# Idle products ahead of the last heads' transposes, and one normalisation statistic between two residual additions

## What was changed

On TensorE, 14 idle products are placed between the transposes of head 11 and those of head 12 (`a_turn(AH - 4)`); the wait for the exponentials of pair 6, which used to stand ahead of the following 8 idle products, now stands ahead of these 14. On VectorE, the addition for the second token half is moved behind the first half's `bn_stats`. What is computed does not change.

```diff
+            def residual(t):
+                dve.wait_ge(y_psum, t + 2)
+                nc.vector.tensor_tensor(xs[:, t, :], S[0][:, t, 0:D], xs[:, t, :], op=ALU.add).then_inc(res_sum, 1)
+
             def layer_norm(n):
                 first = steps[0]
                 for t in range(TT):
                     if n:
                         dve.wait_ge(res_sum, TT * (n - 1) + t + 1)
                     mark(nc.vector.bn_stats(stats[:, t, :], xs[:, t, :]))
+                    if n == 2 and t == 0:
+                        residual(1)
                 for t in range(TT):
                     dve.wait_ge(vstep, first + t + 1)
                     mark(nc.vector.bn_aggr(mv[:, t, :], stats[:, t, :]))
...
-            def residual(n):
-                for t in range(TT):
-                    dve.wait_ge(y_psum, n + t)
-                    nc.vector.tensor_tensor(xs[:, t, :], S[0][:, t, 0:D], xs[:, t, :], op=ALU.add).then_inc(res_sum, 1)
-
...
-            residual(2)
+            residual(0)
             layer_norm(2)
...
+            pe.wait_ge(aexp_ready, 8 * (AH // 2 - 1))
+            idle(S[0][:, 0], 14)
             a_turn(AH - 4)
-            pe.wait_ge(aexp_ready, 8 * (AH // 2 - 1))
             idle(S[0][:, 0], 8)
             a_turn(AH - 3)
             a_outputs(AH // 4 - 2)
```

## The program it belongs to

```python
x = x + xattn(_layernorm(x), ctx_1024, ...)
x = x + attn(_layernorm(x), ...)        # the change: its last heads, and this addition
x = x + ffn(_layernorm(x), ...)         # the change: the statistics of this norm

def attn(x):                            # q, k1, k2, v: 16 heads of 16
    attn_exp = softmax(causal(q @ k1.T * SCALE))
    attn_noise = softmax(causal(q @ k2.T * SCALE))
    attn = attn_exp - sigmoid(lambda_logit) * attn_noise
    attn = attn / maximum(sum(abs(attn)), 1e-6)
    return (attn @ v) @ Wo.T

def _layernorm(x, eps=1e-5):
    return (x - mean(x)) / sqrt(var(x) + eps)
```

## Where the time went without the edit

| what | value |
|---|---|
| median of 3 executions | 517.71 us (516.53 to 517.82) |
| profiled execution, own time | 517.87 us |
| its span in the profile | 516.0 us |
| TensorE matmul busy | 495.0 us (96%) |
| VectorE busy | 356.0 us (69%) |
| ScalarE busy | 289.6 us (56%) |
| GpSimd busy | 322.0 us (62%) |
| chain that ended last: TensorE, VectorE | 82%, 10% |

### One profiled run, no edit

The page is one execution under the profiler, slowest core; times in us unless marked ns, Lnnn a source line. Parts: engine busy times, 40 slices in busy tenths (PEclk is TensorE's granted clock), DMA queues, the critical chain, the costliest instruction groups (busy, mean ns, idle before and its releaser), DMA issues.

```text
span 516.0 us, 7237 instructions
## 1 busy us (share of the span) xinstructions
PE 495.0 (96%) x2567; PEld 325.8 (63%) x2567; DVE 356.0 (69%) x582; ACT 289.6 (56%) x496; POOL 322.0 (62%) x213
## 2 busy tenths in 40 slices
PE   7999999999999999999999999999999687999997
PEld 5878765555654655655546555565568444789997
DVE  3488795877776888867988851532465999436886
ACT  1767844453458664557765545353666887144552
POOL 2423444788788999988999988675696320002552
PEclk9999999999999999999999999999999677999999
DMA  6222002000000000000000434000076000015200
GB/s 224 83 81 82 2 1 93 1 0 2 0 2 0 1 1 1 0 0 2 0 2 1 164 122 204 0 0 2 1 259 230 2 1 1 0 45 176 93 21 22
DMA packets 16268, 24.79 MB, mean 48 GB/s; under 512 B 1639, under 2 KB 12521, under 8 KB 15849
## 3 DMA queue, kind: packets, MB, share of 16 engines
q1 hardware_dynamic: 16232, 24.34, 14.1%
HBM read 24.01 MB, written 0.33 MB: 47 GB/s over the span
## 4 chain that ended last, share of the span: by engine, by line
PE 82%; DVE 10%; POOL 3%; ACT 3%; issue 2%; DMA 1%; DVEq 0%; POOLq 0%; ACTq 0%
PE ACC L1252 21%; PE S L1241 12%; PE S L1242 11%; PE ACC L1498 6%; PE S L1463 5%; PE MX L1138 5%; PE S L1179 3%; PE S L1191 3%; PE MX L1156 3%; DVE mpart L821 2%; DVE at L1015 2%; DVE negmax L999 2%; PE S L1107 2%; PE S L1344 1%; POOL w1l L489 1%
## 5 line engine op out<-in xcount | busy, mean ns | idle before, releaser
L452 POOL TENSOR_TENSOR sum_p<-sum_p,probs 128x512 f32<-128x512 f32 (+1 forms) x123 | 219.9, 1788 | 42.9 <-ACT probs L603 29.0
L603 ACT ACTIVATE probs<-S 128x1024 f32<-128x1024 f32 x128 | 128.8, 1025 | 119.8 <-PE S L1242 110.4
L1252 PE MATMUL ACC<-probs,V 128*64 128x512 f32 x512 | 117.6, 599 | 0.0
L1241 PE MATMUL S<-Q,K 128*128 128x512 f32 x256 | 106.6, 417 | 0.5 <-ACT probs L603 0.4
L1242 PE MATMUL S<-Q,K 65*128 65x512 f32 x256 | 101.3, 396 | 0.0
L827 DVE TENSOR_REDUCE mpart<-MX 128x1 f32<-128x512 f32 x108 | 74.4, 691 | 28.0 <-PE MX L1138 27.2
L1241 PEld LDWEIGHTS S<-Q,K 128*128 128x128 f32 x256 | 48.4, 189 | 40.9 <-issue 25.2
L1252 PEld LDWEIGHTS ACC<-probs,V 128*64 128x64 f32 x512 | 33.6, 136 | 63.1 <-issue 51.8
L873 DVE TENSOR_TENSOR ACC<-ACC,probs 128x512 f32<-128x512 f32 x65 | 45.0, 692 | 31.4 <-ACT probs L603 31.2
L821 DVE TENSOR_REDUCE mpart<-MX 128x2 f32<-128x1024 f32 x40 | 48.9, 1222 | 18.3 <-PE MX L1156 17.2
L494 POOL TENSOR_TENSOR w2hl<-w_sb,w2hl 128x256 fp32r<-128x256 f32 x32 | 23.5, 738 | 50.5 <-ACT w2hl L519 40.4
(11 more groups left out here) (215 smaller groups left out, 894.9 us busy)
## 6 DMA issues: line engine op xcount, KB each, us to landing
w_sb<-w_dram SPq DMA_DIRECT2D x2, 4096.0 KB, 13.8
raw<-ctxT_dram SPq DMA_DIRECT2D x8, 512.0 KB, 3.6
spread<-cw_scratch SPq DMA_DIRECT2D x32, 128.0 KB, 3.1
sw_sb<-sw_dram SPq DMA_DIRECT2D x2, 1024.0 KB, 14.2
wq_sb<-wq_dram SPq DMA_DIRECT2D x1, 1024.0 KB, 6.7
wo_sb<-wo_dram SPq DMA_DIRECT2D x1, 1024.0 KB, 5.0
awk_sb<-awk_dram SPq DMA_DIRECT2D x2, 512.0 KB, 5.2
awq_sb<-awq_dram SPq DMA_DIRECT2D x1, 512.0 KB, 3.9
```

What stands on the lines that cost most here:

```text
L452: nc.gpsimd.tensor_tensor(total[:, cols], total[:, cols], probs[:, T % RING, cols], op=ALU.add).then_inc(psum_added, 1)
L603: nc.scalar.activation(probs[:, T % RING], S[T % 2].rearrange("p u q -> p (u q)"), ACT.Exp, scale=XSCALE).then_inc(probs_ready, 1)
L1241: mm(S[T % 2][:, half, :], K1[g % 2][:, keys], Q1[g % 2][:, cols], start=True, stop=False)
L1252: last = mm(ACC[HD * b:HD * b + HD, 0, :], V[:, t, g * HD:g * HD + HD], probs[:, T % RING, b * 512:b * 512 + 512], start=(t == 0), stop=(t ...
```

## Timing with the edit

The kernel needs nearly the same time, 0.46% less.

The changed kernel took 515.87 us (median of 22 executions, 514.04 to 518.25) against 518.17 us for the kernel before in the same comparison (22 executions, 516.25 to 520.72): ratio 0.9954, 95% interval 0.9941 to 0.9968, or 2.4 us (1.7 to 3.1). The profiled execution took 514.77 us, its span is 512.9 us, where that of before is 516.0 us.

The account below looks back on a forecast made before the run. TensorE and VectorE, waiting for each other at every step, were taken to bound the kernel around the change. 1.18 + 0.25 = 1.43 us off 517.71 us gave 516.3 us, range 515.5 to 517.3.

Parts of the forecast that it names:

- the products would fill the gap, delay nothing and keep the clock: Before head 12's transposes: 14 idle products take 1.6 us of TensorE's 2.36 us gap, ending some 0.75 us before head 12.
- what is won in this stretch reaches the end of the kernel: From the change to the experts' last product: everything hangs on the end of this stretch, so its gain is kept.
- all later steps move up with it: After head 13's transposes: later steps move up by 1.18 us; last transposes wait through ScalarE's copies, not for VectorE's denominators.
- the reordered statistics let the normalisation end 0.35 us earlier: Between the residual additions: one statistics instruction of 0.37 us fits VectorE's 0.44 us wait; normalisation ends about 0.35 us earlier.
- The cut by the idle products: Ahead of the normalised tokens' transposes: behind 29 idle products, weight loads waited only 0.25 us for VectorE, capping the gain.
- The sum of 1.43 us: Whole change: 1.18 us from the clock plus 0.25 us from the normalisation, 0.28%, just short of the 0.3% bound.
- The likeliest case: Whole kernel: a change within 0.3%, chance 0.49, against 0.45 for faster and 0.06 for slower.
- the term of 1.18 us: At full clock, head 13's transposes save 0.32 us (0.87 to 0.55), 16 output products 0.86 us (2.36 to 1.50).
- The way to the other side: At head 12: clock falls anyway, 14 products take 3.2 us, delay transposes and eight idle products 1.8 us; about 519.2 us.

## Afterwards

### Why the prediction came out on the right side and too small

The main cause of the measured gain is the clock of TensorE. With nothing added, it waits 2.0 to 2.4 us with nothing to do for the weights of head 12. In two of three traces with this gap open its granted clock was at 0.50 soon after; in the third it was low already and stayed so for about 3 us more. With 14 idle products in the gap it was at full speed at the latest from head 12's transposes on. From head 12 being ready to the output projection the kernel took 9.60, 9.85 and 10.24 us with the gap open, and 8.61, 8.62 and 8.63 us with it filled. With the products alone the ratio to the kernel before was 0.9971 (0.9953 to 0.9990); with the statistics moved alone it was 1.0004 (0.9989 to 1.0018); with the 14 products put behind head 12's transposes instead, 1.0037 (1.0018 to 1.0057).

- That the products would fill the gap, delay nothing and keep the clock: right in the profiled execution. They took 1.69 us and ended 0.70 us ahead of head 12. The next transposes fell from 0.87 to 0.52 us, the 16 output products from 2.36 to 1.49 us, 1.22 us together; 0.32 + 0.86 = 1.18 us had been forecast.
- That what is won in this stretch reaches the end of the kernel: right. From the router's first product to the end of the span it took 65.7 us before and 65.6 us after.
- That all later steps move up with it, because ScalarE's copies hold the last transposes and not the denominators: right, but close. The transposes of the denominators waited for ScalarE's copy and started at 438.47; VectorE had the denominators at 438.30 (437.87 + 0.43). Another 0.2 us there would have met the next limit.
- That the reordered statistics let the normalisation end 0.35 us earlier, cut to 0.25 us by the 29 idle products ahead of the transposes: the size was wrong. From the start of the second addition to the end of the second statistics it is 1.08 us before (446.05 to 447.13) and 0.89 us after (443.18 to 444.07): the two statistics back to back took 0.74 us, and started 0.08 us before the addition had ended by the profile, while the single one takes 0.43 us and starts 0.04 us after the addition. So VectorE gained 0.19 us and not half of 0.74, and the path to the router 0.20 us. The cut by the idle products never came to bear: the weight loads of the transposes start 0.79 us after VectorE's first scaling instruction both before (448.36 to 449.15) and after (445.29 to 446.08), so VectorE still set their time.
- The sum of 1.43 us: the traces of the two profiled executions show 1.24 + 0.20 = 1.44 us in the changed stretch, but the kernel gained 2.4 us (1.7 to 3.1) in one measurement of 22 executions and 1.7 us (0.7 to 2.6) in another of 12. The likeliest case had been a change within 0.3%, and the first measurement gave 0.46%. The weak step is the term of 1.18 us: it was read from one execution and taken as the price of the slow clock in all. Where that price could be read it was 0.98, 1.23 and 1.62 us (9.60, 9.85 and 10.24 less 8.62). With their mean, 1.28 us, and 0.20 us it makes 1.5 us; this lies within the second measurement and just below the lower end of the first. So the term was only a little too small, and what of the first measurement lies beyond 1.5 us is open. Three traces of the open gap are few, and the traces differ ahead of the change by more than the whole gain: self-attention began between 382.87 and 386.19 us. That the forecast of 516.3 us came near the measured 515.87 us is in part luck: the kernel before took 518.17 us in that comparison and not the 517.71 us reckoned from, and the larger gain made up for it.
- The way to the other side, the products at half speed holding up head 12: it happened in one profiled execution of the changed kernel, where 14 took 2.77 us and held the transposes 0.44 us. The forecast loss of 1.8 us did not follow, for the clock was back by then, the eight products behind took 1.04 us, and the next transposes wait for ScalarE's copy in any case.

Also open: why the executions start differently. The four traces of kernels with the statistics moved reach self-attention at 382.9 to 383.9 us, the four without at 385.3 to 386.2 us. All of that difference has arisen by the first product on the context rows, which starts at 14.6 to 15.6 us against 17.1 to 17.9 us; from there to self-attention all eight take 368.2 to 368.6 us, and the change touches nothing so early. The 12 executions with the statistics alone were no faster. And executions with the same mean granted clock, 0.983, fall into two groups some 2 us apart with the statistics moved or not: 6 of the whole change at 514.1 to 515.2 us and 6 at 516.6 to 517.8 us, with the products alone 514.7, 515.0 and 517.5 us. So the early start is not counted as a gain here; that it is scatter is likely and not shown. In the first measurement 5 of 8 such executions of the whole change lie in the lower group, in the second 1 of 4, which could make part of the difference between 2.4 and 1.7 us.

### What to carry to other kernels

Where TensorE waits in a chain of short steps, price the wait by the clock behind it too: compare the same products at other places in the trace before taking their time as given. Idle products belong into the wait, sized to end before the data come; behind the wait they only hold up what follows (1.9 us slower here). A price that depends on the clock should be read from more than one trace of the same program, and two spans should be compared stretch by stretch, since here 1.63 us of the 3.1 us between them had arisen before the change could act.

### What the runs showed of the hardware that was not expected

The granted clock does not follow from the last wait alone. Behind a gap of 2.23 us it fell from 1.00 to 0.50; behind one of 1.46 us, in the kernel with 7 products, it stayed at 1.00; and in the second traces of the kernel before and of the changed one it was at 0.50 already ahead of the same place. The fall did not come in the gap either: during the gaps of 2.36 and 2.23 us the granted clock was 1.00, the transposes right behind took the 0.55 us of full clock, and 0.50 was reached about 1 to 2 us later (an estimate from windows of 2 us). Also, the 32 products of the first projection, at the start of the kernel, took 8.56 us in the trace of before and 7.07 us in that of the changed kernel, the same instructions at a clock that the records give as 1.00 in both. In two other traces, the second of the kernel before and the one with the 14 products behind head 12's transposes, they took 8.83 us, and there the granted clock is 0.50 from 10 to 12 us. A slow stretch that the records of the first trace do not show is likely, but not shown.
